# Both choices of a tile counted in one product, and the batch norm's centre subtracted earlier, in a graph network's expert layer

## The chip, the cores and the metric

One core of one Trainium2 chip runs the kernel. The metric is the device time of one execution in microseconds; the median of three runs is given. The engines are TensorE (PE; its weight loads are shown as PEld), VectorE (DVE), ScalarE (ACT), GpSimd (POOL) and SyncE (SP, which only issues transfers here).

## What is computed

Four graph layers with residuals over 6250 nodes of 256 features and 100000 edges. The change lies in the first, which sends every node to two of 64 experts and normalizes over all nodes:

```python
x = gc + (feats @ W_res + b_res)                 # 6250 x 256
logits = x @ Wg + bg                             # 64 experts
vals, idx = jax.lax.top_k(logits, 2)
gates = jax.nn.softmax(vals, axis=-1)
# a token's rank in its expert's list, 1024 at most in a list;
# each expert: gelu(rows @ w1 + b1) @ w2 + b2
y = x + core                                     # core: the two experts' rows, weighted by the gates
mean = jnp.mean(y, axis=0)
var = jnp.mean((y - mean) ** 2, axis=0)
return (y - mean) * jax.lax.rsqrt(var + 1e-5) * gamma + beta
```

## The kernel before

The nodes lie in 50 tiles of 125 partitions (`T`, `P`), 256 wide (`D`). The layer's middle is the function `experts` with four stages, one after the other, with a barrier of all engines between them; within a stage each engine has its own queue of instructions in program order, and semaphores tie them together. `staggered(T, (lead, step), ...)` writes such a queue: in round `at` it emits, in the order given, each step for tile `at + lead`.

- **Gate** (`route`, lines 1370 to 1518). `before` (L1393, VectorE, even tiles) and GpSimd (L1420, L1422, odd tiles) finish the rows of `xm`. TensorE transposes a tile (`turn`, L1450), ScalarE copies the columns (L1434), TensorE multiplies by `Wg` (`choose`, L1459), VectorE adds the bias (`logit`, L1498), finds the eight largest (`best`, L1502), their indices (`index`, L1506) and writes `pick`, two interleaved one-hot rows of 64 experts per token (`choice`, L1510). `prefix` on TensorE keeps a running count of the tokens per expert in a PSUM bank, `state`: the previous tile's `pick` times `others`, then this tile's times `earlier`, each as two bf16 products, one per choice (L1465). ScalarE copies the counts out as ranks (L1438). TensorE's leads are 6 (`turn`), 4 (`choose`) and 0 (`prefix`); VectorE's are 9, 3, 2, 1 and 0 (`even`, `logit`, `best`, `index`, `choice`).
- **Rank** (L1546 to 1692). VectorE turns counts and ranks into places: an addition (L1637) and a multiplication (L1638) over all tokens and experts, a sum (L1643), short steps, then a loop of 13 groups of four tiles with three operations each (L1664, L1666, L1669), whose one-hot products TensorE adds up (L1609, L1610). GpSimd makes four small tables at the start. TensorE begins with 12 products that only keep its clock up (`hold_clock`, L1367).
- **FFN** (L1695 to 1829). 162 tiles of 128 tokens are gathered, pass through their expert and are written back to DRAM.
- **Take** (L1832 to 1907), the read-back. SyncE reads each token's two expert rows in groups of five tiles, four groups ahead. VectorE adds them to `xm` with their gates (L1886, `s_y`). After the first tile TensorE sums it (L1869), VectorE scales that to `center` (L1890) and then subtracts `center` from each tile (L1894, `s_yc`), so that the sums of squares lose no digits. ScalarE squares (L1862), TensorE adds up rows and squares (L1872, L1874), and VectorE makes scale and shift from them (L1898 to L1907). A constant taken off all rows doesn't change what the batch norm gives.

Of the kernel before, what the change touches and what calls it, by code (L numbers as in the profile page):

```python
# [28 lines left out]
BF16 = mybir.dt.bfloat16  # L29
ALU = mybir.AluOpType  # L30
# [6 lines left out]
D = 256  # L37
P = 125
# [1331 lines left out]
def route(net, tokens, xm, logits, top, top_i, pick, twos, state):  # L1370
# [8 lines left out]
    with net.phase("route") as ph:  # L1379
# [6 lines left out]
        s_logit, s_top, s_index, s_pick = ph.sem("logit"), ph.sem("top"), ph.sem("index"), ph.sem("pick")  # L1386
        s_exact, s_open, s_ranked = ph.sem("exact"), ph.sem("open"), ph.sem("ranked")
        earlier, others = ph.sb("earlier", [P, P], BF16), ph.sb("others", [P, P], BF16)
        wanted = ((net.root_in, ALU.max, True), (net.root_loop, ALU.add, True), (net.mean_in, ALU.max, False))

        def before(dve, t):
# [6 lines left out]
        with ph.block() as block:  # L1398
# [43 lines left out]
            @block.tensor  # L1442
            def _(pe):
                def turn(t):
                    sem, count = made(t)
                    pe.wait_ge(sem, count)
                    if t >= 3:
                        pe.wait_ge(s_copied, t - 2)
                    for c in (0, 1):
                        mm = pe.transpose(turned[t % 3][:, c * P:(c + 1) * P], node_row(xm, t)[:, c * Q:(c + 1) * Q],  # L1450
                                          net.ident[0:P, 0:P])
                    mm.then_inc(s_turned, 1)

                def choose(t):
                    pe.wait_ge(s_copied, t + 1)
                    if t >= 3:
                        pe.wait_ge(s_logit, t - 2)
                    for c in (0, 1):
                        mm = pe.matmul(product[t % 3][0:P, 0:X_EXP], cols[t % RING][:, c * P:(c + 1) * P], wg[:, c, :],  # L1459
                                       start=(c == 0), stop=(c == 1))  # L1460
                    mm.then_inc(s_product, 1)

                def add_ones(by, t):
                    for k in (0, 1):
                        mm = pe.matmul(state[0:P, 0:X_EXP], by[:, :], pick[:, t, :, k], start=(by is earlier and t + k == 0),  # L1465
                                       stop=(k == 1), skip_group_check=True)
                    return mm

                def prefix(t):
                    pe.wait_ge(s_pick, t + 1)  # L1470
                    if t:
                        pe.wait_ge(s_ranked, t)
                        add_ones(others, t - 1)
                    add_ones(earlier, t).then_inc(s_open, 1)

                hold_clock(pe, net, 4)
                pe.wait_ge(s_w, 32)
                pe.wait_ge(s_exact, 3)
                staggered(T, (RANKED + 1, turn), (RANKED - 1, choose), (0, prefix))
                pe.wait_ge(s_ranked, T)  # L1480
                add_ones(others, T - 1)

            @block.vector
            def _(dve):
# [23 lines left out]
                def choice(t):  # L1508
                    dve.wait_ge(s_index, t + 1)
                    dve.tensor_tensor(pick[:, t, :, :], bc(top_i[:, t, 0:2], 1, [P, X_EXP, 2]), twos[0:P, 0:X_EXP, :],  # L1510
                                      ALU.is_equal).then_inc(s_pick, 1)

                dve.wait_ge(s_w, 32)
                dve.wait_ge(s_exact, 3)
                staggered(T, (9, even), (3, logit), (2, best), (1, index), (0, choice))
                dve.wait_ge(s_root, 2)
                for to in (net.root_loop, net.mean_in):
                    dve.reciprocal(to[:, :], to[:, :])
# [2 lines left out]
def experts(net, tokens, outb):  # L1521
    nc, a = net.nc, net.a
    xm = net.acc_view(D)
    with ExitStack() as ctx:
# [21 lines left out]
        with net.phase("rank") as ph:  # L1546
# [18 lines left out]
            def hots(at, width):  # L1565
# [4 lines left out]
            tile_hot = hots(3 * GROUP * Q * 2, MT)  # L1570
            scratch = net.acc_full[:, T * D + RING * each // 2:2 * T * D]
            turn_of, third, shifted, empty, row_f, spare = (scratch[:, j * MT:(j + 1) * MT] for j in range(6))
            turn_i, turn_bf = ph.sb("turn_i", [P, T, 2]), ph.sb("turn_bf", [P, T, 2], BF16)
            row_number = ph.sb("row_number", [P, 1])
            SECOND = 64
# [3 lines left out]
            s_step, s_diff, s_exp, s_ends, s_end_col, s_end, s_past, s_rows = (  # L1579
                ph.sem(name) for name in ("step", "diff", "exp", "ends", "end_col", "end", "past", "rows"))  # L1580
            by_row, by_turn, small, exp_h = net.bank[4], net.bank[5], net.bank[2], net.bank[3]
            with ph.block() as block:
                @block.gpsimd
                def _(pool):
# [5 lines left out]
                              allow_small_or_imprecise_dtypes=True).then_inc(s_number, 1)  # L1590
                    pool.wait_ge(s_number, 3)
                    pool.tensor_copy(turn_bf[:, :, :], turn_i[:, :, :]).then_inc(s_number, 1)

                @block.tensor
                def _(pe):
                    hold_clock(pe, net, 12)
                    pe.wait_ge(s_ends, 1)
                    pe.matmul(small[0:X_EXP, 0:1], ends[0:1, :], net.ones[0:1, 0:1], start=True, stop=True).then_inc(s_end, 1)
# [28 lines left out]
                def _(dve):  # L1627
                    step = Chain(dve, s_step)
                    dve.tensor_tensor(diff[:, :], top[:, :, 1], top[:, :, 0], ALU.subtract).then_inc(s_diff, 1)
                    dve.memset(zero[:, :], 0.0)  # L1630
                    step(dve.tensor_scalar(count_i[:, :], state[0:P, 0:X_EXP], float(CAP), float(Q - 1), ALU.min, ALU.add))
                    step(dve.tensor_scalar(tiles_i[:, :], count_i[:, :], LANE_BITS, None, ALU.arith_shift_right))
                    step(dve.tensor_scalar(tiles[:, :], tiles_i[:, :], float(FIELD), None, ALU.mult))
# [198 lines left out]
        with net.phase("take") as ph:  # L1832
# [2 lines left out]
            got = [[free[:, (2 * b + k) * wide:(2 * b + k + 1) * wide].rearrange("p (t d) -> p t d", d=D) for k in (0, 1)]  # L1835
                   for b in range(R)]
            sq = free[:, 2 * R * wide:2 * R * wide + SQ * D].rearrange("p (t d) -> p t d", d=D)
            center, gamma, beta, mean = (ph.sb(name, [P, D]) for name in ("center", "gamma", "beta", "mean"))
            s_got, s_y = [[ph.sem(f"got{b}{k}") for k in (0, 1)] for b in range(R)], [ph.sem("y0"), ph.sem("y1")]
            s_w, s_first, s_center, s_yc, s_sq = ph.sem("w"), ph.sem("first"), ph.sem("center"), ph.sem("yc"), ph.sem("sq")  # L1840
            s_sums, s_var, s_root, s_step = ph.sem("sums"), ph.sem("var"), ph.sem("root"), ph.sem("step")
            first, sums, squares = net.bank[0], net.bank[1], net.bank[2]

            with ph.block() as block:
                @block.sync
# [10 lines left out]
                @block.scalar  # L1856
                def _(act):
                    for t in range(T):
                        act.wait_ge(s_yc, t + 1)
                        if t >= SQ:  # L1860
                            act.wait_ge(s_sums, t - SQ + 1)
                        act.activation(sq[:, t % SQ, :], xm[:, t, :], ACT.Square).then_inc(s_sq, 1)  # L1862
# [2 lines left out]

                @block.tensor
                def _(pe):
                    pe.wait_ge(s_y[1], 1)
                    pe.matmul(first[0:P, 0:D], net.ones[0:P, 0:P], xm[:, 0, :], start=True, stop=True).then_inc(s_first, 1)  # L1869
                    for t in range(T):  # L1870
                        pe.wait_ge(s_yc, t + 1)
                        pe.matmul(sums[0:P, 0:D], net.ones[0:P, 0:P], xm[:, t, :], start=(t == 0), stop=(t == T - 1))  # L1872
                        pe.wait_ge(s_sq, t + 1)
                        pe.matmul(squares[0:P, 0:D], net.ones[0:P, 0:P], sq[:, t % SQ, :], start=(t == 0),  # L1874
# [3 lines left out]
                def _(dve):  # L1878
                    for g in range(T // STORE):
                        for k in (0, 1):  # L1880
                            dve.wait_ge(s_got[g % R][k], 32 * (g // R) + 32)
                            for i in range(STORE):
                                t = STORE * g + i
                                if k:
                                    dve.wait_ge(s_y[0], t + 1)
                                dve.scalar_tensor_tensor(xm[:, t, :], got[g % R][k][:, i, :], gate[:, t, k:k + 1], xm[:, t, :],  # L1886
                                                         ALU.mult, ALU.add).then_inc(s_y[k], 1)
                        if g == 0:
                            dve.wait_ge(s_first, 1)
                            dve.tensor_scalar(center[:, :], first[0:P, 0:D], 1.0 / P, None, ALU.mult).then_inc(s_center, 1)  # L1890
                            dve.wait_ge(s_center, 1)
                        for t in range(STORE * g, STORE * g + STORE):
                            dve.wait_ge(s_y[1], t + 1)
                            dve.tensor_tensor(xm[:, t, :], xm[:, t, :], center[:, :], ALU.subtract).then_inc(s_yc, 1)  # L1894
                    step = Chain(dve, s_step)
                    scale, shift = net.bn_scale[:, :], net.bn_shift[:, :]
                    dve.wait_ge(s_sums, T)
# [319 lines left out]
```

## Time and profile before

| | |
|---|---|
| median of three runs | 5581.98 us (5579.68 to 5590.43) |
| span of the profiled execution | 5580.2 us |
| gate stage, in the span | 1281.5 to 1369.1 us |
| rank stage | 1369.1 to about 1420 us |
| FFN | about 1420 to 2079 us |
| read-back with the sums | 2079 to 2150.8 us |
| busy over the span: PE, DVE, ACT, POOL | 81%, 65%, 35%, 65% |

A line of the timeline gives start, duration, engine, the line of the kernel, the operation, what it writes and reads, the shape, and, in brackets, how long the engine had been idle before it and what ended that.
### The profile page before, as it was taken

The page shows a single profiled execution, that of the slowest core. Times are in us where ns is not written, and L with a number is a line of the kernel's source. Part 1 is how long each engine was busy: PE and PEld are TensorE (multiplying, and loading weights), DVE is VectorE, ACT ScalarE, POOL GpSimd, SP SyncE. Part 2 cuts the span into 40 slices and gives each one's busy share as a digit, 9 for nine tenths or more (in the row PEclk, how much of TensorE's full clock was granted, in tenths as well). Part 3 has the DMA queues.
Part 4 walks back from the last instruction along what each step waited for, and adds up shares of the span by engine and source line. Part 5 has one row for each costly group of instructions (what it writes and reads, how often), then busy time and mean ns, then how long its engine had stood idle before and what let it go on. Part 6 is the DMA issues. An engine that isn't in the chain of part 4 may idle for free. (4 is left out here: it accounts for less than half of the span.)

```text
span 5580.2 us, 103605 instructions
## 1 busy us (share of the span) xinstructions
PE 4528.8 (81%) x22630; PEld 3554.6 (64%) x22630; DVE 3627.5 (65%) x11469; ACT 1944.2 (35%) x5997; POOL 3600.2 (65%) x3935
## 2 busy tenths in 40 slices
PE   4677788878899987777777877777666799999998
PEld 3555555557798875555555655444333788888887
DVE  7556666666311129455555556666777799999995
ACT  1322222222322224222222252221000777777774
POOL 0167777774566651777777747777777377777771
PEclk9888988996999999888899888898787899999999
DMA  6255555552899984555555536766554488888885
GB/s 188 62 139 151 148 151 151 152 153 70 277 335 330 330 277 111 143 148 149 150 150 153 151 115 202 203 201 188 162 161 135 136 260 259 260 260 259 260 259 114
DMA packets 688912, 1046.85 MB, mean 188 GB/s; under 512 B 210427, under 2 KB 532825, under 8 KB 687664
## 3 DMA queue, kind: packets, MB, share of 16 engines
q0 software_dynamic: 174048, 461.21, 30.1%
q1 hardware_dynamic: 270449, 411.16, 23.7%
q10 hardware_dynamic: 243904, 168.82, 9.8%
q8 instruction: 180, 2.95, 0.2%
q14 instruction: 331, 2.71, 0.2%
HBM read 809.10 MB, written 237.32 MB: 188 GB/s over the span
## 5 line engine op out<-in xcount | busy, mean ns | idle before, releaser
L856 POOL DMA_INDIRECT agg_msg<-table,src_c x2346 | 2224.0, 948 | 714.3 <-issue 687.5
L964 PE MATMUL bank<-agg_msg,agg_hot 128*125 x4992 | 1674.2, 448 | 724.6 <-SPq L1059 491.2
L964 PEld LDWEIGHTS bank<-agg_msg,agg_hot 128*125 128x125 f32 x4992 | 1004.2, 217 | 1294.5 <-issue 1137.3
L882 DVE TENSOR_TENSOR acc<-acc,bank 125x256 f32 x2496 | 1047.0, 419 | 738.9 <-PE bank L964 716.4
L1967 POOL DMA_INDIRECT tp_src<-table,tp_idx x832 | 807.0, 970 | 296.4 <-issue 252.2
L1981 ACT ACTIVATE tp_hots<-tp_hot,tp_weight 128x125 f32<-128x125 f32 x2496 | 813.6, 390 | 277.3 <-PE bank L1998 237.5
L864 DVE TENSOR_SCALAR agg_hot<-iota_i,dst_p 128x126 f32<-128x126 f32 x2496 | 768.1, 309 | 53.0 <-PEq L1119 29.2
L1998 PEld LDWEIGHTS bank<-tp_msg,tp_hots 128*125 128x125 f32 x4992 | 680.3, 189 | 47.6
L1998 PE MATMUL bank<-tp_msg,tp_hots 128*125 128x128 f32 x4992 | 685.1, 274 | 0.0
L992 ACT ACTIVATE agg_made<-bank,agg_made 128x128 f32<-128x128 f32 x786 | 288.6, 367 | 859.5 <-PE bank L944 817.7
L1994 PE MATMUL bank<-tp_msg,tp_hot 128*125 128x256 f32 x1664 | 558.1, 417 | 29.5 <-DVE tp_msg L2019 28.1
L2032 DVE TENSOR_TENSOR acc<-acc,bank 125x512 f32 x832 | 563.4, 677 | 3.1 <-PE bank L1998 1.5
L944 PE MATMUL bank<-agg_fc,agg_hid 128*128 128x256 f32 x1572 | 494.7, 398 | 3.8 <-ACT agg_made L993 3.8
L983 ACT ACTIVATE agg_hid<-bank 128x384 f32<-128x384 f32 x262 | 128.4, 490 | 957.1 <-PE bank L937 954.9
L2019 DVE TENSOR_TENSOR tp_msg<-tp_weight,tp_src 128x384 f32<-128x384 f32 x832 | 456.4, 549 | 0.0
L1828 DVE COPY ffn_res<-bank 128x256 f32<-128x256 f32 x162 | 68.8, 424 | 512.4 <-DMA expert_rows<-ffn_res,moe_row_of_place 479.3
L944 PEld LDWEIGHTS bank<-agg_fc,agg_hid 128*128 128x128 f32 x1572 | 320.0, 204 | 60.3 <-issue 6.5
L881 DVE TENSOR_TENSOR deg_in<-deg_in,bank 125x1 f32 x832 | 130.0, 156 | 332.0 <-PE bank L964 312.7
L1804 ACT ACTIVATE ffn_hid<-bank,ffn_b 128x128 f32<-128x128 f32 x648 | 184.7, 368 | 448.5 <-PE bank L1780 418.3
L1780 PE MATMUL bank<-ffn_cols,acc 128*128 128x128 f32 x2592 | 319.5, 277 | 12.9 <-DVE ffn_cols L1821 8.6
L1994 PEld LDWEIGHTS bank<-tp_msg,tp_hot 128*125 128x125 f32 x1664 | 245.3, 186 | 121.7 <-issue 40.1
L1780 PEld LDWEIGHTS bank<-ffn_cols,acc 128*128 128x128 f32 x2592 | 303.6, 193 | 17.7 <-DVE ffn_cols L1821 12.3
(355 smaller groups left out, 5251.8 us busy)
## 6 DMA issues: line engine op xcount, KB each, us to landing
tp_weight<-edge_rows SPq DMA_DIRECT2D x832, 130.0 KB
edge_rows<-agg_made ACTq DMA_DIRECT2D x262, 390.0 KB, 3.6
acc<-in_L_w_laid_dram SPq DMA_DIRECT2D x162, 512.0 KB, 5.0
acc<-in_L_gnn_w_dram SPq DMA_DIRECT2D x162, 512.0 KB, 7.0
kept_hots<-acc ACTq DMA_DIRECT2D x208, 252.0 KB, 3.6
tp_hot<-kept_hots SPq DMA_DIRECT2D x208, 252.0 KB, 4.0
agg_msg<-table,src_c POOLq DMA_INDIRECT x2346, 2.9
table<-tab_out SPq DMA_DIRECT2D x40, 560.0 KB
```

The costliest lines, as they stand in the source:

```text
L856: pool.indirect_dma_start(out=msg[:, c % RING_C, 0:D], out_offset=None, in_=table[:, :], in_offset=bass.IndirectOffsetOnAxis(ap=net.src_c[ ...
L864: dve.tensor_scalar(hot[p % HOTS][:, :], net.iota_i[:, 0:HOT_W], net.dst_p[:, p:p + 1], None, ALU.is_equal).then_inc(s_hot, 1)
L882: dve.tensor_tensor(row, row, bank[0:P, 0:D], ALU.add).then_inc(s_add, 1)
L944: pe.matmul(wb[n % 2][:, 0:4 * MUL], hid[j % 2][:, c * Q:(c + 1) * Q], fc2[:, :, :].rearrange("p b n -> p (b n)"), start=True, stop=True). ...
L964: pe.matmul(net.bank[w % BANKS][0:P, 0:sums], hot[w % HOTS][:, 0:P], node_row(msg, slots[w]), start=True, stop=True).then_inc(s_sum, 1)
L1780: mm = pe.matmul(hidden[b % 2][:, j * Q:(j + 1) * Q], w1[b % R][:, c, j * Q:(j + 1) * Q], cols[b % 2][:, c, :], start=(c == 0), stop=(c == ...
L1967: pool.indirect_dma_start(out=src[w % R][:, :], out_offset=None, in_=table[:, :], in_offset=bass.IndirectOffsetOnAxis(ap=idx[w // WPI % 2] ...
L1981: ins = act.activation(hots[w % RM][:, c, :], hot[w // BLOCK % RB][:, w % BLOCK, 0:P], ACT.Copy, scale=weight[w % RW][:, 4 * MUL + 1 + c:4 ...
L1994: pe.matmul(out[:, 0:8:2, :], hot[w // BLOCK % RB][:, w % BLOCK, 0:P], m[:, 0:4, :], start=True, stop=False, skip_group_check=True)
L1998: mm = pe.matmul(out[:, 1:4 + 2 * c:2 + 2 * c, :], hots[w % RM][:, c, :], m[:, 4 + c:8:3 - c, :], start=False, stop=(c == 2), skip_group_c ...
L2019: dve.tensor_tensor(quad, bc(wv[:, 2:4, :], 2, [Q, 2, 3, MUL]), bc(sv[:, 1:4, :], 1, [Q, 2, 3, MUL]), ALU.mult).then_inc(s_msg, 1)
L2032: dve.tensor_tensor(row, row, banks[w % len(banks)][0:P, :], ALU.add).then_inc(s_add, 1)
```

## The change

In the gate stage VectorE adds the two one-hot rows of a tile into `chosen`, a ring of four bf16 tiles, one step behind `choice`; `prefix` multiplies `chosen` once where it multiplied the two halves of `pick`. All of VectorE's other leads in the stage grow by one.

The centre of the batch norm's sums is now the mean of the first tile before the experts' rows are added. It is made at the start of the rank stage (one product, one VectorE operation), and GpSimd subtracts it from all 50 tiles in that stage. The read-back no longer makes or subtracts it; ScalarE's squares and TensorE's sums wait for the multiply-adds themselves.

```diff
+        chosen, s_chosen = [ph.sb(f"chosen{b}", [P, X_EXP], BF16) for b in range(RING)], ph.sem("chosen")
...
                 def add_ones(by, t):
-                    for k in (0, 1):
-                        mm = pe.matmul(state[0:P, 0:X_EXP], by[:, :], pick[:, t, :, k], start=(by is earlier and t + k == 0),
-                                       stop=(k == 1), skip_group_check=True)
-                    return mm
+                    return pe.matmul(state[0:P, 0:X_EXP], by[:, :], chosen[t % RING][:, :], start=(by is earlier and t == 0),
+                                     stop=True, skip_group_check=True)
 
                 def prefix(t):
-                    pe.wait_ge(s_pick, t + 1)
+                    pe.wait_ge(s_chosen, t + 1)
...
+                def both_choices(t):
+                    dve.wait_ge(s_pick, t + 1)
+                    if t >= RING:
+                        dve.wait_ge(s_open, t - RING + 2)
+                    dve.tensor_tensor(chosen[t % RING][:, :], pick[:, t, :, 0], pick[:, t, :, 1], ALU.add).then_inc(s_chosen, 1)
+
...
-                staggered(T, (9, even), (3, logit), (2, best), (1, index), (0, choice))
+                staggered(T, (10, even), (4, logit), (3, best), (2, index), (1, choice), (0, both_choices))
...
+            center = scratch[0:P, 6 * MT:6 * MT + D]
...
+                    pool.wait_ge(s_center, 1)
+                    for t in range(T):
+                        pool.tensor_tensor(xm[:, t, :], xm[:, t, :], center, ALU.subtract).then_inc(s_centered, 1)
...
+                    pe.matmul(center_sum[0:P, 0:D], net.ones[0:P, 0:P], xm[:, 0, :], start=True, stop=True).then_inc(s_first, 1)
                     hold_clock(pe, net, 12)
...
                     dve.memset(zero[:, :], 0.0)
+                    dve.wait_ge(s_first, 1)
+                    dve.tensor_scalar(center, center_sum[0:P, 0:D], 1.0 / P, None, ALU.mult).then_inc(s_center, 1)
...
-                        act.wait_ge(s_yc, t + 1)
+                        act.wait_ge(s_y[1], t + 1)
...
-                    pe.wait_ge(s_y[1], 1)
-                    pe.matmul(first[0:P, 0:D], net.ones[0:P, 0:P], xm[:, 0, :], start=True, stop=True).then_inc(s_first, 1)
                     for t in range(T):
-                        pe.wait_ge(s_yc, t + 1)
+                        pe.wait_ge(s_y[1], t + 1)
...
-                        if g == 0:
-                            dve.wait_ge(s_first, 1)
-                            dve.tensor_scalar(center[:, :], first[0:P, 0:D], 1.0 / P, None, ALU.mult).then_inc(s_center, 1)
-                            dve.wait_ge(s_center, 1)
-                        for t in range(STORE * g, STORE * g + STORE):
-                            dve.wait_ge(s_y[1], t + 1)
-                            dve.tensor_tensor(xm[:, t, :], xm[:, t, :], center[:, :], ALU.subtract).then_inc(s_yc, 1)
```

## Rows read from the trace of the kernel before

**Rows 1.** Windows by stage: length, busy PE, PEld, DVE, ACT, POOL, clock, DMA, GB/s.

```profile
1281.50:1369.10 87.60, 83.69 (x508) 78.70 (x508) 55.48 (x281) 26.80 (x103) 43.63 (x53) 0.54 0.26 75
1369.10:1420.00 50.90, 31.20 (x228) 21.86 (x228) 49.19 (x78) 16.04 (x15) 1.29 (x4) 0.86 0.00 1
2079.00:2150.80 71.80, 48.52 (x202) 37.77 (x202) 61.56 (x159) 19.33 (x52) 0.00 (x0) 0.88 0.82 182
```

**Rows 2.** Windows inside the gate stage, same columns.

```profile
1294.00:1296.00 2.00, 1.63 (x12) 1.64 (x12) 2.00 (x8) 0.49 (x2) 1.92 (x3) 0.62 0.83 234
...
1300.00:1360.00 60.00, 60.00 (x381) 59.97 (x381) 38.63 (x207) 18.55 (x76) 27.47 (x33) 0.50 0.30 87
```

**Rows 3.** Timeline of one round of the gate stage.

```profile
1329.93 0.96 PEld L1459 LDWEIGHTS bank<-route_wg,route_cols 128*125 128x125 f32 x4
...
1330.01 0.27 DVE L1510 TENSOR_TENSOR moe_pick<-moe_top_i,moe_twos 125x128 bf16<-125x128 uint32 x1
...
1330.20 0.48 DVE L1393 SCALAR_TENSOR_TENSOR acc<-acc,root_in 125x256 f32<-125x256 f32 x1
...
1330.77 0.33 PEld L1465 LDWEIGHTS bank<-moe_pick,route_others 125*125 125x125 bf16 x2
...
1330.98 0.34 PEld L1465 LDWEIGHTS bank<-moe_pick,route_earlier 125*125 125x125 bf16 x2
...
1331.12 0.22 DVE L1498 TENSOR_TENSOR moe_mask<-bank,route_bg 125x64 f32<-125x64 f32 x1 [0.44 <-PE bank L1459]
...
1331.51 0.96 PEld L1459 LDWEIGHTS bank<-route_wg,route_cols 128*125 128x125 f32 x4
...
1331.59 0.27 DVE L1510 TENSOR_TENSOR moe_pick<-moe_top_i,moe_twos 125x128 bf16<-125x128 uint32 x1
```

**Rows 4.** Timeline of the gate stage's end: hand-over from VectorE to TensorE.

```profile
1364.14 0.27 DVE L1510 TENSOR_TENSOR moe_pick<-moe_top_i,moe_twos 125x128 bf16<-125x128 uint32 x1
...
1364.46 0.28 PEld L1465 LDWEIGHTS bank<-moe_pick,route_others 125*125 125x125 bf16 x2 [0.59 <-DVE moe_pick L1510]
```

**Rows 5.** Timeline of the gate stage: a GpSimd and a VectorE operation that meet.

```profile
1313.92 0.72 POOL L1422 TENSOR_TENSOR acc<-acc 125x256 f32<-125x256 f32 x1
...
1314.11 0.69 DVE L1510 TENSOR_TENSOR moe_pick<-moe_top_i,moe_twos 125x128 bf16<-125x128 uint32 x1
```

**Rows 6.** Timeline of the rank stage, VectorE.

```profile
1371.05 3.49 DVE L1637 TENSOR_TENSOR moe_mask<-moe_mask,rank_start 125x3200 f32<-125x3200 f32 x1
...
1374.57 6.82 DVE L1638 TENSOR_TENSOR acc<-moe_pick,moe_mask 125x6400 f32<-125x6400 bf16 x1
...
1382.32 6.80 DVE L1643 TENSOR_REDUCE rank_both<-acc 125x100 f32<-125x6400 f32 x1
...
1390.85 0.69 DVE L1664 TENSOR_TENSOR acc<-rank_lane_bf,moe_twos 125x1024 bf16<-125x1024 bf16 x1
...
1391.46 0.83 DVE L1666 TENSOR_TENSOR acc<-rank_tile_bf,moe_twos 125x1296 bf16<-125x1296 bf16 x1
...
1414.97 0.42 DVE L1669 TENSOR_TENSOR acc<-acc,rank_turn_bf 125x512 bf16<-125x512 bf16 x1
```

**Rows 7.** Timeline of the read-back: how the centre is made.

```profile
2087.52 1.21 PE L1869 MATMUL bank<-acc,ones 125*125 125x256 f32 x2 [15.18 <-DVE acc L1886]
2088.97 0.41 DVE L1890 TENSOR_SCALAR take_center<-bank 125x256 f32<-125x256 f32 x1
```

**Rows 8.** Groups of the read-back by line; busy us and mean ns behind the bar.

```profile
L1886 DVE SCALAR_TENSOR_TENSOR acc<-acc,moe_gate 125x256 f32<-125x256 f32 x100 | 40.5, 478 | 12.1 <-DMA acc<-expert_rows 12.1
...
L1894 DVE TENSOR_TENSOR acc<-acc,take_center 125x256 f32<-125x256 f32 x50 | 17.6, 418 | 0.0
```

**Rows 9.** Window inside the read-back, columns of rows 1.

```profile
2081.00:2129.00 48.00, 34.72 (x142) 27.02 (x142) 44.05 (x117) 12.31 (x35) 0.00 (x0) 0.87 1.11 244
```

**Rows 10.** Timeline of the read-back's end.

```profile
2140.16 1.76 DVE L1894 TENSOR_TENSOR acc<-acc,take_center 125x256 f32<-125x256 f32 x5
...
2145.27 0.42 DVE L1898 TENSOR_SCALAR take_mean<-bank 125x256 f32<-125x256 f32 x1 [3.35 <-PE bank L1874]
```

More of the change, by code:

```diff
@@ L1581, in experts @@
             by_row, by_turn, small, exp_h = net.bank[4], net.bank[5], net.bank[2], net.bank[3]
+            center_sum, s_first, s_center, s_centered = net.bank[0], ph.sem("first"), ph.sem("center"), ph.sem("centered")
             with ph.block() as block:
@@ L1837, in experts @@
             sq = free[:, 2 * R * wide:2 * R * wide + SQ * D].rearrange("p (t d) -> p t d", d=D)
-            center, gamma, beta, mean = (ph.sb(name, [P, D]) for name in ("center", "gamma", "beta", "mean"))
+            gamma, beta, mean = (ph.sb(name, [P, D]) for name in ("gamma", "beta", "mean"))
             s_got, s_y = [[ph.sem(f"got{b}{k}") for k in (0, 1)] for b in range(R)], [ph.sem("y0"), ph.sem("y1")]
-            s_w, s_first, s_center, s_yc, s_sq = ph.sem("w"), ph.sem("first"), ph.sem("center"), ph.sem("yc"), ph.sem("sq")
+            s_w, s_sq = ph.sem("w"), ph.sem("sq")
             s_sums, s_var, s_root, s_step = ph.sem("sums"), ph.sem("var"), ph.sem("root"), ph.sem("step")
-            first, sums, squares = net.bank[0], net.bank[1], net.bank[2]
+            sums, squares = net.bank[1], net.bank[2]
             with ph.block() as block:
```

## The prediction

> **What bounds the kernel now.** I read three stages of the trace by their windows, then each by its timeline. The change touches the gate stage (87.6 us), the rank stage (50.9 us) and the read-back of the expert rows with the batch norm's sums (71.8 us) [rows 1]; they follow one another with barriers between, so what each gains or loses lies on the path. The other 5370 us are untouched, and no transfer of theirs runs into these stages: the gate's own DMA share is 0.26, the rank stage's is 0.00 [rows 1].
>
> In the **gate stage** TensorE is busy for 60.00 of 60 us from 1300 on, at a granted clock of 0.50, the 1.2 GHz level; it fell there between 1294 and 1296 (mean 0.62), where TensorE had waited (1.63 us busy of 2) [rows 2]. The timeline shows one tile each 1.58 us: from one tile's logits' product at 1329.93 to the next one's at 1331.51 [rows 3]. VectorE is idle before each bias addition, until the logits' product ends. So TensorE bounds it, and VectorE runs one round ahead: the choice for the prefix at 1332.35 (one round behind that at 1330.77) is written from 1331.59 to 1331.86, 0.49 us early [rows 3].
>
> In the **rank stage** VectorE is busy for 49.19 of 50.90 us, GpSimd for 1.29 [rows 1]. The reader is to see three long operations, of which the first two have two SBUF operands and the third one, and then from 1390.85 to 1415.4 a loop of 13 groups of three bf16 operations with two SBUF operands each, back to back [rows 6].
>
> In the **read-back** VectorE spends 40.5 us on 100 multiply-adds and 17.6 us on 50 subtractions [rows 8]; a group of five tiles takes 10 x 0.405 + 5 x 0.352 = 5.8 us. But the DMA engines are full too: share 1.11 at 244 GB/s over 48 us [rows 9]. The two expert rows of each token are 2 x 6250 x 1 KB = 12.8 MB, or 5.25 us per group at that rate. There are two limits here, 10% apart.
>
> **The change, part by part. 1. Gate: two products fewer.** Two of the four bf16 products of a prefix go. Two of them take 0.21 us (1330.77 to 1330.98) [rows 3]. If TensorE stayed the bound, a tile would take 1.37 us.
>
> **2. Gate: one VectorE step more, and the order.** VectorE now adds the two choices of a tile, and every other lead grows by one. This decides the stage. TensorE's queue holds, in one round: transposes of tile t+6, logits' product of t+4, prefix of t. VectorE's new round: bias addition of t+4, maximum of t+3, index of t+2, choice of t+1, sum of the choices of t. The prefix of t waits for that sum, which stands in VectorE's queue behind the bias addition of t+4, which waits for the product that TensorE issued just ahead of that prefix. Before, the round began with the bias addition of t+3, whose product lay one TensorE round back; this round of slack is gone. Behind the waiting prefix stand the transposes and the product of the next round, so both engines take turns in one closed chain:
> - product issued to bias addition: 1329.93 to 1331.12, 1.19 us [rows 3];
> - bias addition to choice: 1331.12 to 1331.59, 0.47 us [rows 3];
> - choice to the operation behind it: 1330.01 to 1330.20, 0.19 us [rows 3];
> - the new sum, 125x64 in bf16: not in this trace. Between the 64-column addition (0.22) and the 128-column choice (0.27) [rows 3]; I take 0.22, as the width is that of the former. Above, 0.69 if a GpSimd operation holds it up [rows 5];
> - hand-over to TensorE: 1364.41 (1364.14 + 0.27) to 1364.46, 0.05 us [rows 4];
> - prefix and transposes up to the next product: 1330.77 to 1331.51, 0.74, less the 0.21 of the removed products: 0.53 us [rows 3].
>
> The sum is 2.65 us against 1.58, +1.07. 45 rounds have such a product (50 less the first 4, less one interval; the last two have no transposes, before and after alike): **+48.2 us**. The four rounds without a product save 0.21 each, -0.8. GpSimd scales the odd tiles in the first 45 us of the stage and now meets two operations in the chain rather than one; the first sum comes a VectorE step later. I put +2 on both (0 to +6). Gate: **+49.5**; with the chain at 2.5 to 2.85 us, +41 to +62. The cover of the moved steps is gone by construction; the even tiles' update (0.48) still lies in VectorE's new idle time of 1.72 us.
>
> **3. Rank: the centre.** One product, one scaling read from PSUM: the same pair takes from 2087.52 to 2088.97 plus 0.41 in the read-back [rows 7]. VectorE waits for it ahead of the expert counts, and the whole rank chain is queued behind: about **+1.5 us**. The 12 clock-holding products go behind the new one and cost nothing.
>
> **4. Rank: 50 subtractions on GpSimd**, each 125x256 with two SBUF inputs, like those that take 0.72 us in the gate stage [rows 5]: 36 us, to lie beside 49 us of VectorE. By length alone they'd be hidden. But in the gate stage a VectorE choice issued at 1314.11, 0.19 us behind such an operation of GpSimd (1313.92 to 1314.64), ended at 1314.80, 0.69 us in place of 0.27 [rows 5, 3]: the two do not run side by side. I price a meeting at 0.5 us, since in the rank loop the next VectorE operation is ready just as GpSimd begins; the bounds are 0.42 (this row) and 0.72 (the whole operation). The first long operations (3.49 and 6.82) shut GpSimd out but for one each; beside the third (6.80, one operand) and the short steps behind it some 13 subtractions run free, and 1 or 2 at the start. That leaves some 33 for the 39 operations of the loop; where both queues are full, they alternate. 33 + 3 meetings x 0.5 = 18 us. Rank: **+19.5**; +2 if they never meet, +27 if each costs 0.72. GpSimd ends within the loop, and FFN's first gather behind it on that queue waits for the barrier in any case.
>
> The Trainium skill, "SBUF — State Buffer", section "SBUF: two separate sides", calls the pair of ports that VectorE and GpSimd share an exclusive lock, held for the whole instruction by whichever comes first, and counts VectorE operations with two SBUF inputs among those that take it against a GpSimd operation that reads SBUF. By it the loop's bf16 operations would meet GpSimd as the choice does, at up to 0.72 a meeting: an estimate of +27 for the rank stage and 5654 in all, and B below would fall.
>
> **5. Read-back: the subtractions go.** VectorE's group falls to 10 x 0.405 = 4.05 us, and next late is the DMA: 12.8 MB at 244 GB/s from 2081 end at about 2133.5 (an estimate from [rows 9]), or up to 2 us later as the queues run empty unevenly. Behind the last landing VectorE needs five multiply-adds, but TensorE's two products per tile set the end: from the first subtraction of the last group to the mean it was 2140.16 to 2145.27, 5.1 us [rows 10], and this chain now hangs on the first multiply-add, begun at 2134 to 2136 plus 0.4. The end comes at 2139.5 to 2141.5, not 2145.27: **-5** (bounds -2 and -9; the full 17.6 needs a DMA that isn't there).
>
> Sum: +49.5 + 19.5 - 5 = **+64**. The profiled execution spans 5580.2 us; the median of the runs is 5581.98, 1.8 above it. 5580.2 + 64 + 1.8 = **5646 us**.
>
> **Rivals.** *A, the closed chain as above*, 5646: for it speaks the order of the two queues, against it nothing that I find. *B, the subtractions slide between VectorE's operations unhindered*: rank +2, total +46.5, 5628. Rows 5 speak against it, though that operation is no 16-bit loop [rows 5]. *C, the clock stays at 2.4 GHz in the gate stage*: the parts of the chain on TensorE (1.19 and 0.53) halve, the round is 1.79, +9.5 + 1 for the gate, total +25, 5607. Against it: the clock fell while TensorE waited, and 60 us of full work at 1.2 GHz didn't bring it back [rows 2]. *D, not slower*: the sums of the choices arrive before TensorE reaches the prefix, so the two removed products are what counts: 45 rounds x -0.21 and -0.8, gate -10. It decides from the point where the sum of tile t ends before the product of t+4 does, which is 1.1 us earlier than the chain allows. With the rank's +19.5 and the read-back's -5 this is +4, 5586; with B's rank it is -13, 5569, faster.
>
> **How the numbers follow.** A 0.78, B 0.10, C 0.04, D with meetings 0.05, D without 0.03. Some 0.2% (11 us) is what a measurement tells from no change; so faster 0.03, same 0.05, slower 0.92. The range takes in B and A with its bounds (gate +41 to +62, rank up to +27, read-back -9 to -2; not all at one end at once): 5617 to 5668.
>
> **What would show it.** Gate: a round of 2.5 to 2.85 us, TensorE idle about 0.9 us before each `earlier` or `others` product, released by VectorE's new sum, clock 0.50. A round near 1.4 shows D, near 1.8 C. Rank: the loop's operations some 0.5 us longer than their 0.69 and 0.83 [rows 6], GpSimd busy to near the stage's end; unchanged durations show B. Read-back: VectorE idle before each group, waiting for DMA, mean at about 2140.5 less 2079 = 61.5 us from its start against 66.3. The prediction is wrong above all if VectorE's bias addition doesn't wait for the product of the same round.

## The result, and the profile after

| | before | after |
|---|---|---|
| median, runs side by side | 5580.83 us (5553.24 to 5590.43) | 5640.32 us (5637.71 to 5644.51) |
| ratio | | 1.0133, 95% 1.0098 to 1.0169 |
| span of the profiled execution | 5580.2 us | 5642.7 us |
| gate stage | 87.3 | 133.8 |
| rank stage, to FFN's first operation | 51.1 | 71.7 |
| FFN | 658.8 | 657.7 |
| read-back, first transfer to the mean | 66.2 | 61.6 |
| all behind it | 3434.9 | 3436.3 |

The change costs 1.3%. Between the two profiled executions that is +46.5 in the gate stage, +20.6 in the rank stage and -4.6 in the read-back. FFN and the rest differ by no more than they do by themselves: over all profiles below FFN lies between 649 and 659, the rest between 3434 and 3444.

The windows of the kernel after, of the same stages and with the same columns as [rows 1] (gate, rank, read-back to the mean), and one inside the gate stage, as in [rows 2]:

```profile
1281.60:1415.40 133.80, 84.55 (x408) 71.70 (x408) 61.18 (x331) 26.81 (x104) 44.04 (x53) 0.53 0.17 49
1415.40:1487.10 71.70, 38.45 (x230) 28.39 (x230) 69.25 (x80) 16.04 (x15) 56.22 (x54) 0.66 0.00 1
2144.80:2206.40 61.60, 47.44 (x200) 37.33 (x200) 41.37 (x100) 21.29 (x51) 0.00 (x0) 0.90 0.97 213
...
1300.00:1405.00 105.00, 65.24 (x323) 57.73 (x322) 46.31 (x258) 19.79 (x80) 27.58 (x33) 0.50 0.17 49
```

TensorE issued 100 products fewer in the gate stage and yet took 46 us longer: from 1300 to 1405 it was busy for 65 us of 105, and VectorE for 46. No engine is the bound there any more. One round of its timeline, as in [rows 3], shows who waits for whom:

```profile
1360.02 0.96 PEld L1460 LDWEIGHTS bank<-route_wg,route_cols 128*125 128x125 f32 x4
...
1361.20 0.23 DVE L1497 TENSOR_TENSOR moe_mask<-bank,route_bg 125x64 f32<-125x64 f32 x1 [1.32 <-PE bank L1460]
...
1361.67 0.27 DVE L1509 TENSOR_TENSOR moe_pick<-moe_top_i,moe_twos 125x128 bf16<-125x128 uint32 x1
1361.86 0.22 DVE L1516 TENSOR_TENSOR route_chosen<-moe_pick 125x64 bf16<-125x64 bf16 x1
1362.13 0.18 PEld L1465 LDWEIGHTS bank<-route_chosen,route_others 125*125 125x125 bf16 x1 [1.16 <-DVE route_chosen L1516]
...
1362.62 0.54 PEld L1460 LDWEIGHTS bank<-route_wg,route_cols 128*125 128x125 f32 x2
```

The reader sees a ring. The bias addition (L1497) waits 1.32 us for TensorE's logits, TensorE's prefix (L1465) waits 1.16 us for the sum of the choices (L1516), and the next tile's logits stand behind that prefix: 1.18 + 0.47 + 0.19 + 0.27 + 0.49 = 2.60 us from product to product, where it was 1.58.

VectorE's rank stage, the timeline of [rows 6], with the new centre (L1643, as in [rows 7]) in its first line:

```profile
1416.66 0.42 DVE L1643 TENSOR_SCALAR acc<-bank 125x256 f32<-125x256 f32 x1 [0.90 <-PE bank L1606]
...
1417.25 0.70 DVE L1645 TENSOR_SCALAR rank_tiles_i<-rank_count_i 125x64 int32<-125x64 int32 x1
...
1420.75 3.92 DVE L1650 TENSOR_TENSOR moe_mask<-moe_mask,rank_start 125x3200 f32<-125x3200 f32 x1
1424.70 7.23 DVE L1651 TENSOR_TENSOR acc<-moe_pick,moe_mask 125x6400 f32<-125x6400 bf16 x1
...
1432.53 6.80 DVE L1656 TENSOR_REDUCE rank_both<-acc 125x100 f32<-125x6400 f32 x1
1439.37 0.72 DVE L1657 CAST rank_both_i<-rank_both 125x100 int32<-125x100 f32 x1
...
1445.64 1.09 DVE L1677 TENSOR_TENSOR acc<-rank_lane_bf,moe_twos 125x1024 bf16<-125x1024 bf16 x1
1446.66 1.35 DVE L1679 TENSOR_TENSOR acc<-rank_tile_bf,moe_twos 125x1296 bf16<-125x1296 bf16 x1
...
1471.44 1.35 DVE L1679 TENSOR_TENSOR acc<-rank_tile_bf,moe_twos 125x1296 bf16<-125x1296 bf16 x1
1472.71 0.68 DVE L1682 TENSOR_TENSOR acc<-acc,rank_turn_bf 125x1024 bf16<-125x1024 bf16 x1
```

The loop's operations take 1.21 and 1.35 us where they took 0.69 and 0.83, until 1472.71, and 0.68 from there on. That is where GpSimd ends, as its new line shows (count, then minimum, median and maximum in ns, first and last start; the counterpart of [rows 5]):

```profile
L1602 POOL TENSOR_TENSOR acc<-acc x50: 717/744/7301, 1417.2 to 1470.9; 125x256 f32<-125x256 f32 x50
```

The longest, 7.30 us, lay behind VectorE's long multiplication (L1651). And the end of the read-back, the timeline of [rows 10], with the multiply-adds of [rows 8] alone:

```profile
2196.52 2.07 DVE L1897 SCALAR_TENSOR_TENSOR acc<-acc,moe_gate 125x256 f32<-125x256 f32 x5 [0.72 <-DMA acc<-expert_rows]
2198.99 2.07 DVE L1897 SCALAR_TENSOR_TENSOR acc<-acc,moe_gate 125x256 f32<-125x256 f32 x5 [0.40 <-DMA acc<-expert_rows]
2201.24 2.07 DVE L1897 SCALAR_TENSOR_TENSOR acc<-acc,moe_gate 125x256 f32<-125x256 f32 x5 [0.18 <-DMA acc<-expert_rows]
2206.41 0.42 DVE L1902 TENSOR_SCALAR take_mean<-bank 125x256 f32<-125x256 f32 x1 [3.11 <-PE bank L1885]
```

VectorE now waits for the transfers before every half group, as [rows 9] let expect (20 waits, 23.5 us in all, where it was 2 waits and 12.1 us): 17.6 us of subtractions are gone, and 4.6 us of time.

### The profile page after: what moved, and what is told of

It reads as the page before. It is cut to its first block and busy times, and to the rows that moved or that the text cites. A ratio compares the mean times of both kernels' runs of the same rounds, so it can differ in the third digit from the quotient of the medians.

```text
span 5642.7 us, 103500 instructions
## 1 busy us (share of the span) xinstructions
PE 4522.9 (80%) x22530; PEld 3536.0 (63%) x22530; DVE 3638.0 (64%) x11469; ACT 1948.7 (35%) x5997; POOL 3657.3 (65%) x3985
## 5 line engine op out<-in xcount | busy, mean ns | idle before, releaser
L964 PEld LDWEIGHTS bank<-agg_msg,agg_hot 128*125 128x125 f32 x4992 | 991.5, 215 | 1316.8 <-issue 1164.1
L2036 DVE TENSOR_TENSOR acc<-acc,bank 125x512 f32 x832 | 617.9, 743 | 3.2 <-issue 1.3
L2023 DVE TENSOR_TENSOR tp_msg<-tp_weight,tp_src 128x384 f32<-128x384 f32 x832 | 511.0, 614 | 0.0
L944 PEld LDWEIGHTS bank<-agg_fc,agg_hid 128*128 128x128 f32 x1572 | 315.8, 201 | 58.6 <-issue 6.6
L1793 PEld LDWEIGHTS bank<-ffn_cols,acc 128*128 128x128 f32 x2592 | 303.6, 193 | 16.5 <-DVE ffn_cols L1834 12.1
```

The lines of the kernel that those rows point to most:

```text
L944: pe.matmul(wb[n % 2][:, 0:4 * MUL], hid[j % 2][:, c * Q:(c + 1) * Q], fc2[:, :, :].rearrange("p b n -> p (b n)"), start=True, stop=True). ...
L964: pe.matmul(net.bank[w % BANKS][0:P, 0:sums], hot[w % HOTS][:, 0:P], node_row(msg, slots[w]), start=True, stop=True).then_inc(s_sum, 1)
L1793: mm = pe.matmul(hidden[b % 2][:, j * Q:(j + 1) * Q], w1[b % R][:, c, j * Q:(j + 1) * Q], cols[b % 2][:, c, :], start=(c == 0), stop=(c == ...
L2023: dve.tensor_tensor(quad, bc(wv[:, 2:4, :], 2, [Q, 2, 3, MUL]), bc(sv[:, 1:4, :], 1, [Q, 2, 3, MUL]), ALU.mult).then_inc(s_msg, 1)
L2036: dve.tensor_tensor(row, row, banks[w % len(banks)][0:P, :], ALU.add).then_inc(s_add, 1)
```

## The experiments

**The two halves alone.** *Gate part only*, the change's `route` in the kernel before:

```diff
-                    pe.wait_ge(s_pick, t + 1)
+                    pe.wait_ge(s_chosen, t + 1)
...
-                staggered(T, (9, even), (3, logit), (2, best), (1, index), (0, choice))
+                staggered(T, (10, even), (4, logit), (3, best), (2, index), (1, choice), (0, both_choices))
```

> The kernel before with the gate stage's part of the change alone. Closed chain (A): a round of 2.60 us with a product of the logits and TensorE waiting for the new sum in each, gate stage +46 us, everything else as before: 5581 + 46 = 5627 us. If the two removed products are what counts (D): a round near 1.37 us, gate -10, 5571 us, and all of the loss lies in the rank stage.

*Centre part only*, the change's `experts` in the kernel before:

```diff
+                    for t in range(T):
+                        pool.tensor_tensor(xm[:, t, :], xm[:, t, :], center, ALU.subtract).then_inc(s_centered, 1)
...
-                            dve.tensor_tensor(xm[:, t, :], xm[:, t, :], center[:, :], ALU.subtract).then_inc(s_yc, 1)
```

> The kernel before with the centre's part alone: made in the rank stage, subtracted there by GpSimd, not in the read-back. Meetings of GpSimd and VectorE: rank stage +19 us, read-back -4.5 us, together +15: 5596 us. If the two engines ran side by side (B): rank +2, read-back -4.5, 5578 us.

The window of the gate stage with the gate part only, and the three stages with the centre part only:

```profile
1284.10:1418.00 133.90, 85.22 (x409) 71.94 (x409) 58.33 (x332) 26.87 (x104) 43.15 (x54) 0.53 0.17 49
```

```profile
1282.20:1369.30 87.10, 83.62 (x508) 78.59 (x509) 55.56 (x281) 26.87 (x104) 43.66 (x54) 0.54 0.26 76
1369.30:1440.90 71.60, 38.83 (x230) 28.62 (x230) 69.53 (x81) 16.01 (x15) 56.78 (x54) 0.66 0.00 1
2097.20:2156.90 59.70, 47.64 (x200) 38.35 (x200) 41.30 (x101) 21.28 (x51) 0.00 (x0) 0.89 0.95 219
```

The halves don't touch one another: the gate part brings the whole +46.6 (5628.79 us, ratio 1.0118, 1.0083 to 1.0152), the centre part +20.5 in the rank stage and -6.5 in the read-back. Its total is only 1.0026 (1.0003 to 1.0049; 5577.99 us) where its stages give +14 of 5580, 0.25%: that agrees. But the kernel before had a median of 5559.76 beside these runs, not 5581. That is taken up below.

**Is it the order, or the added operation?** One number in the kernel before shortens the lead of the transposes and of the logits' products by a round; no operation is added or removed:

```diff
-    RANKED = 5
+    RANKED = 4
```

> The kernel before with one number changed: TensorE's transposes and logits' products (and the column copies) one round less ahead. No operation is added or removed, pick is still counted in two products. VectorE's round then begins with a product issued just ahead of the prefix that waits for that round's choice. Closed chain: 1.19 + 0.47 + 0.27 + 0.05 + 0.74 = 2.72 us a round, +1.14 on 46 rounds: gate +52 us, about 5633 us. If the order costs nothing by itself: 1.58 us a round, 5581 us.

The gate's window:

```profile
1281.80:1419.40 137.60, 95.56 (x509) 82.40 (x509) 52.31 (x282) 26.73 (x104) 43.37 (x54) 0.52 0.17 48
```

And a round of its timeline:

```profile
1350.23 0.23 DVE L1498 TENSOR_TENSOR moe_mask<-bank,route_bg 125x64 f32<-125x64 f32 x1 [1.94 <-PE bank L1459]
...
1351.03 0.29 PEld L1465 LDWEIGHTS bank<-moe_pick,route_others 125*125 125x125 bf16 x2 [1.02 <-DVE moe_pick L1510]
...
1351.73 0.96 PEld L1459 LDWEIGHTS bank<-route_wg,route_cols 128*125 128x125 f32 x4
...
1352.91 0.23 DVE L1498 TENSOR_TENSOR moe_mask<-bank,route_bg 125x64 f32<-125x64 f32 x1 [1.54 <-PE bank L1459]
```

The same ring, 2.68 us a round, and a stage of 137.6 us (5632.81 us in all, one execution). The lost round of slack alone makes the loss; the added operation in it (0.19) is about paid for by the two products that it saves (0.21).

**Giving the round back.** The whole change, with the transposes, the logits' products and the even tiles' update one round earlier again:

```diff
-    RANKED = 5
+    RANKED = 6
...
-                staggered(T, (10, even), (4, logit), (3, best), (2, index), (1, choice), (0, both_choices))
+                staggered(T, (11, even), (4, logit), (3, best), (2, index), (1, choice), (0, both_choices))
```

> The changed kernel with TensorE's transposes and logits' products (and the column copies and the even tiles' update that go with them) one round further ahead, so that VectorE's round again begins with a product from TensorE's round before. Nothing is taken out: the sum of the choices, its hand-over and the single product stay. Closed chain: TensorE bounds the round again, 1.58 - 0.21 = 1.37 us at 1.2 GHz; gate 57 us shorter than in the changed kernel, 5640 - 57 = 5583 us. If the added VectorE step and its hand-over themselves cost the time: a round near 2.6 us stays, 5640 us.

Its gate stage, and 35 us inside:

```profile
1285.10:1345.60 60.50, 50.04 (x409) 42.60 (x409) 54.33 (x332) 27.09 (x104) 48.96 (x54) 0.95 0.38 109
1300.00:1335.00 35.00, 29.44 (x275) 27.04 (x274) 34.76 (x222) 16.92 (x68) 33.58 (x35) 1.00 0.45 130
```

5574.76 us (ratio 1.0024, 1.0006 to 1.0042). The ring is open, but the size was missed: I had reckoned with the 1.2 GHz level of [rows 2] and a round of 1.37, and the clock stayed at 1.00. VectorE is then the bound (34.76 of 35), GpSimd close behind. Against the 87.3 of the first profile that looks like a gain of 27 us, and yet the total isn't faster than the kernel before.

**Which VectorE operations does GpSimd hold up?** Three kernels with the whole change, in which GpSimd's 50 operations are others or fewer. *Memsets*, which read nothing, into unused rows, so that no centre is subtracted:

```diff
-                        pool.tensor_tensor(xm[:, t, :], xm[:, t, :], center, ALU.subtract).then_inc(s_centered, 1)
+                        if t >= 16:
+                            pool.wait_ge(s_centered, t - 15)
+                        pool.memset(scratch[0:P, 6 * MT + (1 + t % 16) * D:6 * MT + (2 + t % 16) * D], 0.0).then_inc(s_centered, 1)
```

> The changed kernel with GpSimd's 50 subtractions replaced by 50 fills of unused rows of the same size: the centre isn't subtracted, which the batch norm takes off again up to rounding. If only a GpSimd operation that reads SBUF holds VectorE up: VectorE's loop at its old 0.69 and 0.83 us, rank stage +1.3 us for the centre, 5640 - 18 = 5622 us. If any GpSimd operation does: the fills (0.31 us each) meet VectorE's short steps and the loop, 25 to 40 times 0.15 to 0.3 us: rank +5 to +13.

*Copies in place*, with one input, again without the centre:

```diff
-                        pool.tensor_tensor(xm[:, t, :], xm[:, t, :], center, ALU.subtract).then_inc(s_centered, 1)
+                        pool.tensor_copy(xm[:, t, :], xm[:, t, :]).then_inc(s_centered, 1)
```

> The changed kernel with GpSimd's 50 subtractions replaced by 50 copies of the same rows onto themselves, one SBUF input in place of two: the centre isn't subtracted, which the batch norm takes off again up to rounding. If any reading GpSimd operation holds VectorE up for its own length: meetings at 0.2 to 0.25 us (copies take 0.40), fewer of them in the loop since the copies are sooner done: rank +6 to +9, 5628 to 5631 us. If only a pair of inputs does: rank +1.3, 5622 us.

*Every other subtraction*; the other 25 are left out:

```diff
-                    for t in range(T):
+                    for t in range(0, T, 2):
```

> The changed kernel with every other subtraction left out (25 of 50), so the sums of the batch norm are of rows of which half are centred and the output is wrong by that. In the changed kernel the first 25 were done before VectorE's loop began. So the loop should run at its old 0.69 and 0.83 us, and what is left is the centre and the short steps that met GpSimd ahead of the loop: rank +8.5 in place of +19.4, 5629 us. If the cost were one share for every subtraction: rank +10.4.

The rank stage, first as a timeline with memsets, then as groups by line (busy us and mean ns behind the bar) with copies and with 25 subtractions:

```profile
1416.65 12.90 POOL L1604 MEMSET acc<- 125x256 f32 x50 [0.38 <-DVE acc L1645]
1416.76 0.26 DVE L1647 TENSOR_SCALAR rank_tiles_i<-rank_count_i 125x64 int32<-125x64 int32 x1
...
1417.05 0.26 DVE L1648 TENSOR_SCALAR rank_tiles<-rank_tiles_i 125x64 f32<-125x64 int32 x1
...
1418.39 3.49 DVE L1652 TENSOR_TENSOR moe_mask<-moe_mask,rank_start 125x3200 f32<-125x3200 f32 x1
...
1421.92 6.82 DVE L1653 TENSOR_TENSOR acc<-moe_pick,moe_mask 125x6400 f32<-125x6400 bf16 x1
```

```profile
L1602 POOL COPY acc<-acc 125x256 f32<-125x256 f32 x50 | 27.1, 595 | 0.4 <-DVE acc L1643 0.4
...
L1677 DVE TENSOR_TENSOR acc<-rank_lane_bf,moe_twos 125x1024 bf16<-125x1024 bf16 x12 | 8.2, 680 | 0.0
...
L1657 DVE CAST rank_both_i<-rank_both 125x100 int32<-125x100 f32 x1 | 6.3, 6331 | 0.0
```

```profile
L1602 POOL TENSOR_TENSOR acc<-acc 125x256 f32<-125x256 f32 x25 | 26.9, 1114 | 0.4 <-DVE acc L1643 0.4
L1677 DVE TENSOR_TENSOR acc<-rank_lane_bf,moe_twos 125x1024 bf16<-125x1024 bf16 x12 | 8.2, 680 | 0.0
...
L1657 DVE CAST rank_both_i<-rank_both 125x100 int32<-125x100 f32 x1 | 0.7, 711 | 0.0
```

With memsets, which ran one behind the other for 12.90 us, no VectorE operation that met them is longer than before by more than 0.05 us, and the rank stage is 52.3 us, +1.2: the centre's own price. So the first short steps and the two long operations are held up by a GpSimd operation that reads, and not by one that only writes. The last memset ended at 1429.55, before the cast (1436.06) and the loop (1437.76): whether memsets would hold those up is not shown.

25 subtractions end before the loop begins; the loop keeps its 680 ns, and the stage is still +7.5 (58.6). Of that 1.3 is the centre and 0.5 the two long operations; the other 5.7 lie in the short steps ahead of the loop, the one-operand ones too: the cast takes 0.71 us in place of 0.21.

The copies also end before the loop and cost +8.3 (59.4), but 6.1 of it in one place: the cast stood 6.33 us, from 1437.79 to 1444.12, while 0.40 us copies ran one behind the other, the last from 1444.3. The expectation's +6 to +9 came out, but not by the short meetings that it named. In all, the three kernels took 5614.05, 5624.74 and 5620.34 us, one execution each.

**A version without either fault.** The gate with its round given back, as above; the centre made late in the rank stage, and subtracted by VectorE in the FFN stage, a tile in every third of its 162 tiles:

```diff
-                    for t in range(T):
-                        pool.tensor_tensor(xm[:, t, :], xm[:, t, :], center, ALU.subtract).then_inc(s_centered, 1)
...
+                    def take_center(t):
+                        if t % 3 == 0 and t // 3 < T:
+                            dve.tensor_tensor(xm[:, t // 3, :], xm[:, t // 3, :], center, ALU.subtract)
```

> The kernel with the extra round of lead in the gate stage and the centre kept, but subtracted by VectorE between the FFN's tiles, one tile of rows for every third tile of the FFN, where VectorE is busy for 126 of 660 us; the centre itself is scaled where VectorE waits 0.5 us in the rank stage for the product of the ends. Gate -10, rank 0, FFN 0, read-back -4.5: 5581 - 14.5 = 5566 us. If VectorE's 50 subtractions hold up GpSimd's gathers and scatters, or a copy that TensorE waits for, the FFN grows by up to 50 x 0.4 = 20 us and the whole is slower than before, 5586 us.

Its rank stage is 52.0, its FFN 652.0, its read-back 58.5: the centre costs no more than 0.9 us here and the read-back's gain stays. The total is 5556.04 us (5553.02 to 5574.97), 84 us below the changed kernel, but 0.9988 (0.9970 to 1.0006) of the kernel before: no difference that can be told. Its profile had a gate stage of 79.2, in which the clock fell, as two windows show:

```profile
1295.00:1300.00 5.00, 3.17 (x27) 2.90 (x28) 5.00 (x28) 1.68 (x8) 4.83 (x6) 0.96 0.44 129
1300.00:1305.00 5.00, 5.00 (x30) 4.88 (x28) 4.07 (x22) 1.78 (x8) 4.75 (x7) 0.50 0.43 127
```

At that level its round is 1.37 us, as the prediction's first part gave for two products fewer.

**Does the clock have to fall?** The same, with one product that only keeps the clock up ahead of the first two prefixes; the same kernel once more without it; and the kernel before twice more, unchanged:

```diff
+                    if t < 2:
+                        hold_clock(pe, net, 1)
                     pe.wait_ge(s_chosen, t + 1)
```

> The kernel of e7_best with one clock-holding product of TensorE ahead of the first two prefixes, where TensorE waited 1.0 and 0.9 us for VectorE in e7_best and the granted clock fell from 1.00 to 0.50 at 1299.6 us; in e3_slack, with the same gate stage otherwise, these waits were 0.3 and 0.4 us and the clock stayed. If the clock of the whole stage hangs on these waits: gate 60.5 us as in e3_slack in place of 79.2, 18.7 us less than e7_best, the rest as there: a span near 5550 us. If the clock falls anyway at a later wait: gate 70 to 79 us.

> The kernel of e7_best once more, beside e9_held on the same chip: if the early waits fall out differently from one execution to the next, the gate stage may take either 79 us at 1.2 GHz or 60.5 us at 2.4 GHz; if it is fixed by the program, 79 us again.

> The kernel before, unchanged, profiled once more: beside the experiments most of its executions took 5546 to 5560 us and some 5575 to 5600, and the execution profiled first took 5580. If the gap of some 25 us is the clock of the gate stage, an execution near 5553 us has that stage at a granted clock of 1.00 and some 60 to 65 us long in place of 87.3, with the other stages as before. If it lies elsewhere, the gate stage is 87 us long in every execution.

> As e11_before, a second look, so that there is one execution of each length to compare if they fall out differently: gate 60 to 65 us with a total near 5553 us, or 87 us with a total near 5580.

A window with the held product, then one each of the first and the second further profile of the kernel before:

```profile
1300.00:1305.00 5.00, 4.00 (x38) 3.59 (x38) 5.00 (x33) 2.18 (x9) 4.83 (x6) 1.00 0.44 128
```

```profile
1300.00:1310.00 10.00, 9.77 (x106) 9.03 (x105) 9.68 (x58) 4.95 (x20) 9.58 (x11) 1.00 0.44 130
```

```profile
1330.00:1340.00 10.00, 9.10 (x94) 8.10 (x92) 8.86 (x59) 4.61 (x19) 3.92 (x5) 1.00 0.39 113
```

| gate stage, us | clock stays 1.00 | clock falls to 0.50 |
|---|---|---|
| kernel before | 58.5, 58.4 | 87.3 (and 87.1 with the centre part only) |
| round given back | 60.5, 60.5; 62.5 with the held product | 79.2 |
| changed gate, with or without the centre part | not seen | 133.8, 133.9; 132.0 to 133.8 in the variants |
| short lead | not seen | 137.6 |

The kernel before has **two gate lengths**, 58.4 and 87.3 us, and which one it gets differs from execution to execution; its two further profiles were of executions of 5554.67 and 5553.94 us. Their 29 us are about what lies between its fastest run in the first table (5553.24) and its median there (5580.83). In all six profiles with the ring closed the clock was down.

Whether the held product helps is not shown, since the same kernel without it kept the clock too (60.5 us, total 5552.45). The kernel with the held product came out at 5549.76 us (5543.89 to 5569.93), 0.9989 (0.9973 to 1.0005) of the kernel before.

## Why the prediction was right, and where it was not

5646 was forecast and 5640.3 measured; the total, the sign and the mechanism (A) held. Not every step did, and the total owes part of its closeness to luck.

- **Gate, +49.5 forecast, +46.5 measured.** The ring held within 0.04 us in each of its parts: 1.18, 0.47, 0.19, 0.27 and 0.49 us against 1.19, 0.47, 0.19, 0.27 and 0.53. 45 rounds of +1.02 less 0.8 are 45.1, and 1.4 remain for the start and the meetings with GpSimd, where I had put 2. Rival D fell with the short lead, where order alone cost 50.3 us.
- **Rank, +19.5 forecast, +20.6 measured, from other parts.** The centre is +1.3 (forecast 1.5). "Beside the third and the short steps behind it some 13 subtractions run free" failed. The one-operand reduction is free indeed, 6.80 us before and after, but the short steps are not: from the cast to the loop it was 1.69 us (1389.16 to 1390.85) and is 6.27 (1439.37 to 1445.64), and ahead of the first long operation, from the counts (L1644, begun at 1417.00) to 1420.75, 3.75 us in place of 1.65 (1369.40 to 1371.05): +6.7 in all. The two long operations are 0.4 longer each, but the second's 0.4 fills most of a wait for TensorE that stood behind it before (0.52), so the two cost 0.5 together. The "33 for the 39 operations of the loop" are 23 (1445.64 to 1472.71, one every 1.18 us, where it was one every 0.65), +0.53 each, 12.1 in all. 1.3 + 6.7 + 0.5 + 12.1 = 20.6. The price of a meeting, 0.5, was right; where the meetings lie was not, and that the two errors cancelled is luck. With half the subtractions that showed: +7.5, not half of 20. The short steps before, for the lines of the timeline after shown above:

```profile
1369.40 0.16 DVE L1631 TENSOR_SCALAR rank_count_i<-bank 125x64 int32<-125x64 f32 x1
1369.60 0.29 DVE L1632 TENSOR_SCALAR rank_tiles_i<-rank_count_i 125x64 int32<-125x64 int32 x1
...
1389.16 0.21 DVE L1644 CAST rank_both_i<-rank_both 125x100 int32<-125x100 f32 x1
```

- **Rival B fell**: subtractions do not slide by. By the rule of the Trainium skill, "SBUF — State Buffer", section "SBUF: two separate sides", that I had weighed, the two engines exclude each other, and a VectorE operation with two SBUF inputs meets only a GpSimd operation that reads. The trace agrees: the two long operations took 3.49 and 6.82 us beside memsets, 3.92 and 7.23 beside subtractions. The same rule sets no such condition for VectorE's two-port performance modes. No run here shows the mode of the one-operand steps, which subtractions held up (`rank_tiles_i` and `rank_tiles`, 0.70 and 0.65 us) and memsets did not (0.26 each); if they run in such a mode, the trace differs from the rule there. The 0.72 a meeting that I had taken from its whole-instruction lock as the most for the loop was not reached: the loop paid 0.53.
- **Read-back, -5 forecast, -4.6 measured** (-5 to -8 in the variants), for the reason given: DMA was next late, and VectorE waited for it 23.5 us.
- **The step that failed without showing in the total** is the first: "TensorE bounds it", at 1.2 GHz. That is true of the one profiled execution and not of the kernel. When the clock stays up, the gate of before is 58.4 to 58.5 us and VectorE and GpSimd are as full as TensorE (9.68 and 9.58 of 10, beside 9.77). Rival C, "the clock stays at 2.4 GHz", was therefore put against the wrong baseline: I held against it that the clock had not come back, and never asked whether it has to fall. For the changed gate C did not occur in any profile. Against the shorter gate of before the change costs 75 us there, not 46, and the gate part alone stood 69 us above the kernel before of its own side-by-side runs (5628.79 against 5559.76). That the difference came near +64 is therefore luck in part: three of the four executions of before in the first table took 5580 to 5590 us, the profiled one among them, but of the 29 beside the first experiments 23 took less than 5567. Likewise the two products that the change removes are worth about 8 us (79.2 for 87.3) with the clock down and nothing with it up (60.5 for 58.5).

**Open:** why the clock falls in one execution and not in the next. In the kernel before, the wait of TensorE's weight loads for the picks doesn't tell them apart: in its first profile, where the clock fell, the first two were

```profile
1292.84 0.19 PEld L1465 LDWEIGHTS bank<-moe_pick,route_earlier 125*125 125x125 bf16 x2 [0.79 <-DVE moe_pick L1510]
...
1294.36 0.21 PEld L1465 LDWEIGHTS bank<-moe_pick,route_others 125*125 125x125 bf16 x2 [0.72 <-DVE moe_pick L1510]
```

and in its last one, where it stayed,

```profile
1294.16 0.19 PEld L1465 LDWEIGHTS bank<-moe_pick,route_earlier 125*125 125x125 bf16 x2 [0.74 <-DVE moe_pick L1510]
1295.91 0.19 PEld L1465 LDWEIGHTS bank<-moe_pick,route_others 125*125 125x125 bf16 x2 [0.95 <-DVE moe_pick L1510]
```

With the round given back, the first two waits of this kind, for the sums of the choices, were 1.15 and 1.05 us where the clock fell and 0.26 and 0.51 in both executions that kept it without the held product; with that product they were 1.25 and 0.78, and the clock stayed. So long waits and no held product came together only once, and these profiles can't tell what the product did.

## What to carry to other kernels

Before adding a step to one of two engines that feed each other through fixed leads, write both queues down and count the rounds of slack; if the count reaches zero, the round is the sum of the whole ring, whatever work is saved (2.60 us here for 1.58), and one lead more can open it: here it needed no further buffer. An operation moved to an idle GpSimd is not hidden beside VectorE if it reads SBUF, as the subtractions and copies showed here: price each neighbouring VectorE operation, short ones too, and look for a place where VectorE itself has idle time, as FFN had here. And profile the kernel before more than once: a stage whose clock falls in some executions gives two baselines, and a saving may exist in only one.

## What was not expected of the hardware

- The gate's clock: TensorE fully busy for 60 us at 0.50 did not raise it [rows 2], while another execution held 1.00 through 35 us in which TensorE was busy for 29.44.
- One short VectorE cast stood for 6.33 us beside copies of 0.40 us each on GpSimd: with copies the two engines did not take turns as they did with subtractions, where the operations of the loop waited some 0.5 us each. Why the cast was not let in between is open.
- GpSimd's memsets of 125x256 (0.31 us) cost the VectorE operations that met them nothing, its copies and subtractions of the same shape did.
